# A ten-deep query ring, a K/V stage without the bf16 copy of x, and weight pieces dealt out anew

**Profile.** How to read it: one execution, slowest core, us unless ns; L and a number is a source line. 1 busy time by engine, 2 the same in 40 slices (tenths; PEclk the granted TensorE clock), 3 DMA queues, 4 the chain that set the end, 5 groups by cost and what they waited for, 6 DMA issues and landing times.

```text
span 6059.5 us, 90538 instructions; the slowest of 8 cores (6036.9 to 6059.5 us)
## 1 busy us (share of the span) xinstructions
PE 5635.7 (93%) x26000; PEld 2500.9 (41%) x26000; DVE 3909.2 (65%) x4421; ACT 3321.0 (55%) x3651; POOL 441.0 (7%) x809
## 2 busy tenths in 40 slices
PE   6989879899999999799999997999999979999996
PEld 2444334344444444244444442444444424444442
DVE  7454455488887666756667778666677786664544
ACT  5554455588886555655555556555555565552110
POOL 0122222000000000100000000000000000000001
PEclk9999889999999999999999999999999999999998
DMA  8999999433333222434433333344334333335533
GB/s 275 267 287 286 289 302 278 111 94 96 83 98 115 90 94 89 150 118 134 153 118 130 132 125 132 123 134 154 117 131 132 124 132 125 132 134 171 174 111 132
DMA packets 297851, 919.57 MB, mean 152 GB/s; under 512 B 39840, under 2 KB 40096, under 8 KB 273312
## 3 DMA queue, kind: packets, MB, share of 16 engines
q1 hardware_dynamic: 239184, 705.07, 37.3%
q0 software_dynamic: 58192, 208.72, 11.0%
HBM read 773.12 MB, written 208.67 MB: 162 GB/s over the span
## 4 chain that ended last, share of the span: by engine, by line
PE 69%; DVE 5%; ACT 4%; issue 4%; DMA 0%; DVEq 0%; ACTq 0%; SPq 0%; POOL 0%; POOLq 0%
PE PS L1134 42%; PE PS L1187 13%; PE PS L1174 12%; ACT A L1208 3%; DVE A L1284 1%; DVE A L1446 1%; DVE A L1436 1%; DVE A L1433 1%; DVE A L1450 1%; PE PS L1140 0%; PE PS L1141 0%; ACT A L1222 0%; DMA A<-KS 0%; PE PS L1137 0%; PE PS L1145 0%
## 5 line engine op out<-in xcount | busy, mean ns | idle before, releaser
L1208 ACT ACTIVATE A<-PS,A 128x1024 bf16<-128x1024 f32 x2048 | 2258.6, 1112 | 1502.4 <-PE PS L1174 1314.8
L1134 PE MATMUL PS<-A 128*128 128x512 bf16 x12544 | 3035.7, 380 | 33.8 <-ACT A L1254 15.8
L1284 DVE TENSOR_TENSOR A<-A 128x1024 f32<-128x1024 f32 x1536 | 1841.9, 1221 | 293.4 <-ACT A L1208 275.1
L1134 PEld LDWEIGHTS PS<-A 128*128 128x128 fp8e4 (+1 forms) x12544 | 1229.6, 98 | 1532.8 <-issue 73.0
L1187 PE MATMUL PS<-A 128*128 128x512 bf16 x4096 | 1227.7, 381 | 161.7 <-ACT A L1208 158.7
L1174 PE MATMUL PS<-A 128*128 128x512 bf16 x4096 | 1227.9, 382 | 3.0 <-DMA A<-KS 3.0
L1187 PEld LDWEIGHTS PS<-A 128*128 128x128 bf16 x4096 | 381.2, 98 | 703.7 <-issue 297.2
L1174 PEld LDWEIGHTS PS<-A 128*128 128x128 bf16 x4096 | 401.7, 98 | 494.4 <-issue 20.5
L480 DVE TENSOR_REDUCE A<-A 128x128 f32<-128x1024 f32 x256 | 310.7, 1220 | 381.8 <-DMA A<-wq 212.9
L369 PE MATMUL PS<-A 128*128 128x512 bf16 x2048 | 478.8, 395 | 37.5 <-ACT A L282 35.7
L372 PE MATMUL PS<-A 128*128 128x512 fp8e4 x2048 | 458.3, 383 | 22.6 <-ACT A L282 18.8
(11 more groups left out here) (90 smaller groups left out, 2380.7 us busy)
## 6 DMA issues: line engine op xcount, KB each, us to landing
A<-WBS SPq DMA_DIRECT2D x128, 1056.0 KB, 5.5
A<-x SPq DMA_DIRECT2D x384, 256.0 KB, 10.3
A<-wq SPq DMA_DIRECT2D x128, 512.0 KB, 14.0
A<-wo SPq DMA_DIRECT2D x128, 512.0 KB, 13.3
A<-WQS SPq DMA_DIRECT2D x128, 512.0 KB, 3.8
A<-WOS SPq DMA_DIRECT2D x128, 512.0 KB, 3.4
RF<-A POOLq DMA_DIRECT2D x192, 256.0 KB, 4.8
A<-RF SPq DMA_DIRECT2D x192, 256.0 KB, 2.8
```

The source lines that it names most:

```text
L1134: last = t.matmul(out, W[:, j, :], rhs, start=(j == 0), stop=(j == x.n - 1))
L1208: s.activation(tk.pt[g % 4], c.ps[:, 1024 * (g % 2):1024 * (g % 2) + 1024], AF.Exp, bias=c.negu[:, i % 2:i % 2 + 1]).then_inc(tk.ex, 1)
L1284: v.tensor_tensor(tk.acc[p % 2], tk.acc[p % 2], tk.pt[g % 4], ALU.add).then_inc(tk.ac, 1)
```

**Old kernel.**

| | us |
|---|---|
| median of three runs | 6066.2 |
| lowest | 6059.53 |
| profiled execution | 6061.03 |
| its span, slowest core | 6059.5 |

**Task.**

```python
# x: (4, 4096, 4096), 32 heads, 8 K/V heads, head dim 128
def bitnet_linear(x, weight, scale):
    s = maximum(mean(abs(weight), axis=1), 1e-8)
    return einsum('bsi,oi->bso', x, sign(weight)) * (s * scale)
q, k, v = (bitnet_linear(x, w, sc) for w, sc in qkv)         # k, v: 8 heads, repeated 4 times
att = softmax(q @ k.T / sqrt(128)) @ v
x = layernorm(x + bitnet_linear(att, o_weight, o_scale))
gate = top2_softmax(x @ gate_w.T)                            # 8 experts
ffn = x @ base_w.T + base_b + 2 * sum_e gate[e] * (x @ A[e].T) @ B[e]   # rank 16
x = layernorm(x + ffn)
```

**Modification.** The K/V block no longer stores x in bf16 (XB) nor casts the LoRA factors; at the turn of a query tile GpSimd loads the tile's x from the f32 input, cast on the way, and at the start of the token block it casts the LoRA factors straight into place. The pieces become 35 in each of the groups 1 to 6 and 46 in the last (before: 38 in each, the last with what remained), and in ScalarE's and VectorE's order they come after the evacuations of the same step. The scaled queries and their score bounds get ten buffers instead of two, and `lead` says how many heads ahead the plan projects: in the layer norm heads of a tile it rises from 2 to 9, and then falls to 2 again.

```diff
+RUN = 10
-    c.XB = scr("XB", [3, 128, 16384])
-    c.LBS = scr("LBS", [128, 4096])
-    W_EACH = 38
+    W_EACH, W_ALL = 35, 256
     def pieces(self, gi, k):
-        a = 64 + self.W_EACH * (gi - 1)
-        return range(min(a + self.W_EACH * k // 16, 328), min(a + self.W_EACH * (k + 1) // 16, 328))
+        a = self.W_EACH * (gi - 1)
+        n = self.W_EACH if gi < NG - 1 else self.W_ALL - a
+        return range(64 + a + n * k // 16, 64 + a + n * (k + 1) // 16)
...
 def kv_act(c, kv, s):
-            for n in kv.pieces(gi, k):
-                take_w(n)
             if 1 <= k <= 8:
                 square_k(gi, k - 1)
             elif k >= 10 and k % 2 == 0:
                 evac_v(gi, k - 9)
+            for n in kv.pieces(gi, k):
+                take_w(n)
...
 def kv_dve(c, kv, v):
-            for n in kv.pieces(gi, k):
-                piece(n)
             if 1 <= k <= 8:
                 evac_k(gi, k - 1)
...
                 norm_max(gi, k - 5)
+            for n in kv.pieces(gi, k):
+                piece(n)
...
 def kv_pool(c, kv, g):
-    def store_x(gi):
-        for j in range(4):
-            g.wait_ge(kv.xc, 32 * gi + 8 * j + 8)
-            g.dma_start(c.XB.ap()[GROUPS[gi] - 1, :, j * 4096:j * 4096 + 4096],
-                        kv.XG[gi % 2][:, 8 * j:8 * j + 8, :].rearrange("p a b -> p (a b)")
-                        ).then_inc(kv.xs, 16)
...
 class Plan:
+    def lead(self, q, u):
+        if q == 0:
+            return 1 if u < 28 else 2
+        a = 15 if q == 1 else 13
+        if u < a:
+            return 2
+        if u < 19:
+            return 2 + 7 * (u - a + 1) // (19 - a)
+        return 2 + max(0, 7 * (30 - u) // 11)
     def order(self):
-            if i + 1 < last:
-                at = 0
-                if u == 31:
-                    at = len(todo) // 2
-                todo.insert(at, ("Q", (i + 1) // 32, i + 1))
+            heads = list(range(nq, max(nq, min(i + self.lead(q, u) + 1, last))))
+            nq += len(heads)
+            turn = any(h % 32 == 0 for h in heads)
+            others = len(todo)
+            for j, h in enumerate(heads):
+                at = others * j // len(heads) + j
+                if h % 32 == 0:
+                    at = max(at, len(todo) // 2)
+                todo.insert(at, ("Q", h // 32, h))
             total = sum(self.LEN[k] for k, _, _ in todo)
             if total <= 40:
-                first, end = (5, 13) if u == 31 else (0, 13)
+                first, end = (5, 13) if turn else (0, 13)
...
 class Tok:
-        self.qt = [c.b16(r + 18432 + 1024 * j, 512) for j in range(2)]
+        self.qt = [c.b16(r + (18432 + 1024 * j if j < 2 else 31744 + 1024 * j), 512) for j in range(RUN)]
...
 def tk_sp(c, tk, pl, sy):
-        elif what == "X":
-            sy.wait_ge(tk.fu, pl.done("Q", n - 1, 32 * n - 1))
-            sy.dma_start(c.XG[:, 8 * x:8 * x + 8, :].rearrange("p a b -> p (a b)"),
-                         c.XB.ap()[n - 1, :, x * 4096:x * 4096 + 4096]).then_inc(tk.xl[x], 16)
...
 def tk_pool(c, tk, pl, g):
-    g.dma_start(c.WBS.ap()[:, :, 4096:4224], c.LBS.ap().rearrange("p (a b) -> a p b", a=32)
-                ).then_inc(tk.ll, 16)
+    for j in range(4):
+        g.dma_start(c.LAS.ap()[:, j * 1024:j * 1024 + 1024], c.lat.ap()[j, :, :]).then_inc(tk.ll, 16)
+        g.dma_start(c.WBS.ap()[8 * j:8 * j + 8, :, 4096:4224].rearrange("a p b -> p a b"),
+                    c.lbt.ap()[j, :, :].rearrange("p (a b) -> p a b", a=8)).then_inc(tk.ll, 16)
...
+        elif tok[0] == "M" and tok[3] == 32 and pl.fills[tok[1]].x in (31, 63, 95) \
+                and pl.fills[tok[1]].kind == "Q":
+            qt = (pl.fills[tok[1]].x + 1) // 32
+            g.wait_ge(tk.fu, pl.comp[tok[1]])
+            for j in range(4):
+                g.dma_start(c.XG[:, 8 * j:8 * j + 8, :],
+                            c.x.ap()[qt, 8 * j:8 * j + 8, :, :].rearrange("a p b -> p a b")
+                            ).then_inc(tk.xl[j], 16)
```

More of the change, by code:

```diff
@@ L120, in declare @@
     c.nm = f32(k + 2628, 1)
-    c.negu = f32(k + 2632, 2)
     c.lg = f32(k + 2640, 32)
@@ L129, in declare @@
     c.w8x = b16(k + 3312, 512)
-    assert k + 4336 + 64 <= 212800
+    c.negu = f32(k + 4400, RUN)
+    assert k + 4400 + 4 * RUN <= 212800
     c.PS = st.enter_context(nc.psum_tensor("PS", [128, 4096], F32))
@@ L156, in __init__ @@
         self.wqb = [c.f8(r + 1024 * j, 1024) for j in range(4)]
-        self.wlb = [c.b16(r + 4096 + 2048 * j, 1024) for j in range(2)]
         self.tmp = c.f32(r + 8192, 512)
@@ L188, in __init__ @@
         self.vs = sems(c, "kv_vstore", 2)
-        self.lst = sems(c, "kv_lora_store", 2)
-        self.xs = sem(c, "kv_xstore")
         self.nk = sem(c, "kv_nk")
     def pieces(self, gi, k):
-        a = 64 + self.W_EACH * (gi - 1)
-        return range(min(a + self.W_EACH * k // 16, 328), min(a + self.W_EACH * (k + 1) // 16, 328))
+        a = self.W_EACH * (gi - 1)
+        n = self.W_EACH if gi < NG - 1 else self.W_ALL - a
+        return range(64 + a + n * k // 16, 64 + a + n * (k + 1) // 16)
     def tiles(self, gi):
-        return [t for t in range(64) if gi and self.W_EACH * (gi - 1) <= 4 * t + 3 < self.W_EACH * gi]
+        return [t for t in range(64) if gi and self.group_of(t) == gi]
     def group_of(self, t):
-        return (4 * t + 3) // self.W_EACH + 1
+        return min((4 * t + 3) // self.W_EACH + 1, NG - 1)
     def misc(self, gi, what, j=0):
@@ L231, in load_w @@
             sy.wait_ge(kv.ws, n - kv.NW + 1)
-            sy.wait_ge(kv.wabs, min(n - kv.NW + 1, 320))
+            sy.wait_ge(kv.wabs, n - kv.NW + 1)
         k = n - 64
@@ L239, in load_w @@
             src = c.wq.ap()[k // 4, k % 4, :, :]
-        elif k < 256:
+        else:
             src = c.wo.ap()[k // 4 - 32, k % 4, :, :]
[L242 to L245, removed]
         sy.dma_start(kv.wst[n % kv.NW], src).then_inc(kv.wl[n % kv.NW], 16)
@@ L271, in cast_x @@
             s.wait_ge(kv.out, 16 * (gi - 1))
-            if GROUPS[gi - 2] in (1, 2, 3):
-                s.wait_ge(kv.xs, 64 * GROUPS[gi - 2])
         s.activation(kv.XG[gi % 2][:, dc, :], kv.xst[n % kv.NX], AF.Copy).then_inc(kv.xc, 1)
@@ L286, in take_w @@
         m = n - 64
[L287 to L297, removed]
+        if m >= 4:
+            s.wait_ge(kv.wst_done[m % 4], dma_no(m - 4, 4))
+        s.activation(kv.wqb[m % 4].rearrange("p (d j o) -> p d j o", d=4, j=2),
+                     src.rearrange("p (d o j) -> p d j o", d=4, j=2),
+                     AF.Sign, saturate=False).then_inc(kv.ws, 1)
     def square_k(gi, ko):
@@ L471, in piece @@
         m = n - 64
-        if m >= 256:
-            return
         tl, q = m // 4, m % 4
@@ L580, in store_w @@
         g.wait_ge(kv.ws, n + 1)
[L581 to L588, removed]
+        dst = c.WQS if m < 128 else c.WOS
+        g.dma_start(dst.ap()[m // 4 % 32, :, (m % 4) * 1024:(m % 4) * 1024 + 1024],
+                    kv.wqb[m % 4]).then_inc(kv.wst_done[m % 4], 16)
     def store_k(gi, ko):
@@ L615, in kv_pool @@
     for gi in range(1, NG):
-        if GROUPS[gi] in (1, 2, 3):
-            store_x(gi)
         for k in range(16):
@@ L630, in kv_pool @@
         g.wait_ge(kv.vs[j], dma_no(14 + j, 2))
-        g.wait_ge(kv.lst[j], dma_no(6 + j, 2))
-    g.wait_ge(kv.xs, 64 * 3)
 class Fill:
@@ L751, in order @@
         self.whole("N", 0, 0)
+        nq, norms = 1, []
         self.toks.append(("S", 0))
@@ L758, in order @@
             first, end = 0, 16
-            if i + 1 < last:
-                at = 0
-                if u == 31:
-                    at = len(todo) // 2
-                todo.insert(at, ("Q", (i + 1) // 32, i + 1))
+            heads = list(range(nq, max(nq, min(i + self.lead(q, u) + 1, last))))
[7 more added lines that the diff above has]
+                todo.insert(at, ("Q", h // 32, h))
             total = sum(self.LEN[k] for k, _, _ in todo)
             if total <= 40:
-                first, end = (5, 13) if u == 31 else (0, 13)
+                first, end = (5, 13) if turn else (0, 13)
             done, at, cur, pos = 0, 0, None, 0
-            n_step = None
             for p in range(NP):
@@ L774, in order @@
                     self.whole("D", (i - 1) // 32, i - 1)
-                if n_step == p:
-                    self.whole("N", (i + 1) // 32, i + 1)
+                while norms and (norms[0][0] <= g or p == 15 and norms[0][1] == i + 1):
+                    h = norms.pop(0)[1]
+                    self.whole("N", h // 32, h)
                 if stats and p == 6:
@@ L791, in order @@
                         if self.fills[cur].kind == "Q":
-                            n_step = min(p + 2, 15)
+                            norms.append((g + 2, self.fills[cur].x))
                         elif self.fills[cur].kind == "G":
@@ L1018, in tk_loads @@
         out.append((at["V", g] if i else -1, "V", n, 0))
-    for qt in range(1, NQT):
-        for j in range(4):
```

(24 more changed lines are left out.)

**Estimate beforehand.** The prediction took full DMA engines to bound the K/V block, and exponentials waiting behind VectorE to idle TensorE in the layer norm heads. It summed 6066 - 75 (K/V) - 90 (run-ahead) + 35 (x load) = 5936 us, between 5860 and 6015.

**Effect.** New time over old: 0.970, so faster.

The changed kernel runs in 5874 to 5883 us, the kernel before in 6059 to 6066 us: a ratio of 0.970, 95% interval 0.9685 to 0.9716. Executions in which one die ran at a lower clock, three of six for each kernel, are left out of this, and the medians over all six (5926.93 and 6281.47 us) are not compared. The profiled execution took 5882.59 us, with a span of 5881.1 us on its slowest core.

The account below looks back on a forecast made before the run.

Parts of the forecast that it names:

- The gain of the run-ahead: Layer norm heads of tiles 1 to 3: seven Q projections a tile moved in, 30 of 48 us counted three times, 90 us.
- the loss from the load of x: Tile turns: x reads twice the bytes, stalling TensorE some 25 us at the first, about 5 at each later; 35 us.
- the K/V term: K/V block: 18.9 MB fewer transfers give 65 us, pieces moved into the last group perhaps 25 more; taken as 75 us.
- this 18: Layer norm heads: VectorE and ScalarE take on the moved queries' norms and evacuations, so only 30 of 48 us count.
- 25 us for pieces moved into the last group: K/V block, last group: moved pieces use part of the 0.38 of DMA time free there, perhaps 25 us.
- TensorE's own work: K/V block: 512 matmuls or 110 us a group, close behind the transfers' 115 us.
- The 22 us of the LoRA factors: K/V block: 6.3 MB of LoRA loads and stores dropped, part of the 18.9 MB counted as 65 us.

**Why the prediction had the direction right, and where it was short.**

The forecast was 5936 us, 130 below 6066; the kernel runs in 5874 to 5883, some 183 below. The direction, both sources of the gain and the one loss were right. The gain of the run-ahead was put too low and the loss from the load of x too high, and the K/V term came near partly by luck.

- **The main cause is the run-ahead: Q projections moved out of heads in which TensorE is full into the layer norm heads, in which it idles.** It is worth 127 us of the 186 by which the median core's span fell, by cutting both traces at the same heads; with the ten query buffers kept but the run-ahead held at two heads, the kernel took 6008 to 6012 us, some 130 more. The prediction had 90 us here: 48 us of matmuls a tile, less 18 for the work that follows a projection. The step that failed is this 18: that VectorE and ScalarE, busy 72 to 84 and 58 to 72 us of 100, "take on the norms and evacuations of those queries, so those heads get longer. I count 30 of the 48". The heads did get longer, but by 8, 6 and 6 us; the tiles gave 38, 40 and 50 us, the last with eight projections moved instead of seven. TensorE's idle time in these heads fell from 46 to 49 us a tile to 15 or 16 (the time in which no matmul runs). That VectorE and ScalarE were busy 72 to 84 and 58 to 72 us of 100 meant room for seven queries; they are busy up to 86.6 and 74.6 afterwards.
- **The clock is a part that the prediction left out.** In the layer norm heads the granted clock was 0.93, 0.91 and 0.97 in the stretches that it quoted; TensorE waited in them for the exponentials, and over the whole kernel these waits fell from 158.7 us in 141 to 68.7 us in 86. With the projections in between the clock is 1.00 in the same kind of stretch, so the matmuls that were there already got cheaper too. As an estimate, the time in these heads times the share of the clock that was not granted is 12, 5 and 5 us in the tiles 1 to 3 before and 2, 0 and 0 now (medians of the cores), which makes the clock at most some 20 of the 127 us. No run measured it by itself.
- **The K/V block: 75 us forecast, 81 measured; the cause was right, and the number is near partly by luck.** Transfers at 290 GB/s set its pace, more than TensorE or the order of the work. The forecast had 65 us for the bytes of the stores of x (12.6 of the 18.9 MB, so 43 us) and of the LoRA factors (22 us), and 25 us for pieces moved into the last group, and took 75 because TensorE's own work comes next. With the bf16 copy of x stored again and read by nothing, the block takes 42 us more; with 38 pieces in six groups instead of 35, 35 us more. With only the old order of pieces and evacuations, which the forecast did not price, it takes 12 us more. (They add up to 89, so they overlap by some 8.) The 22 us of the LoRA factors were not there to be gained: their pieces lay in the last group, where the transfers had room, and with the same 28 weight pieces that group takes 110.6 us without them where it took 109.5 with them. They made room for the pieces that were moved there, which the forecast counted by themselves; no run put them back. The forecast had named TensorE's own work, 110 us a group, as the next limit: the groups 1 to 7 now take 108 to 115 us, with TensorE busy 96 to 100 us of 100, while the transfers are still full. Both limits lie close together.
- **The load of x at the turn of a tile: 35 us forecast, about 20 measured (15, 3.6 and 1.7 us at the three turns, medians of the cores).** The mechanism was right for the first turn: 13.3 us of waits for x and matmuls at half the clock after them; with x loaded from a bf16 copy there, the last four heads take 100.7 us instead of 112 to 120. The forecast had 25 us there, and took 8.4 to 31.2 us as the landing times before; but the 31.2 belongs to the stores of the copy, and its loads landed after 8.4 to 16.5 us. The f32 loads now land in 13.3 to 40.3. The other 4.5 us that tile 0 lost are a projection that the plan puts there and takes out of tile 3. At the later turns, with 5 us each in the forecast, no wait for x shows: the projections from old and new x lie far enough apart. What is lost there comes by a path that the forecast did not have, stores of F rows that GpSimd issues behind the loads and that land only after up to 31.5 us; with a bf16 copy loaded by SyncE instead, the last four heads of these tiles take 149 us on every core, against up to 157.

The sum by what was measured is 6049 - 81 - 127 + 18 + 4 = 5863 us, in spans of the median core; the losses at the later turns are within the 127, and the last 4 are the tail and the O heads. Against the range of 5860 to 6015 us, the measured 5874 to 5883 us lie at the lower end.

A wait can be named after the wrong engine. The largest TensorE wait of the old K/V block is put down to VectorE, 75.3 us in five waits, and the change reorders just those VectorE instructions. Yet the old order with lighter transfers has 13.3 us of it, and the new order with the store of x back has 42.0 us. VectorE's work for TensorE stood in its order behind weight pieces, and VectorE waited for these to land: 2.76 and 1.50 us for two of them within one such wait of TensorE.

**What to carry to other kernels.**

Where stages alternate between an engine that is full and the same engine idle, look for work whose inputs are ready early, give its results buffers, and move it into the idle stage: busy shares of 72 to 84% on the engines that hold that stage up left room for it. The Trainium skill, "Perfetto Trace Analysis", section "Optimization Strategy", says that in kernels with several regimes interleaving them may improve performance; here that was worth 127 us, for 22 moved projections with some 151 us of matmuls. In a stage bound by transfers, count bytes for each group and compare them with the compute of the same group, and lay the work so that no group exceeds it; the engine that a wait names may itself be waiting for a transfer. Before a load is moved to another engine's queue, look at what else that engine issues right behind it, and who waits for that.

**What the runs showed of the hardware that was not expected.**

A DMA by GpSimd that reads f32 and writes bf16 on the way lands a quarter of x (2.1 MB read), four of them issued in a row, in 13.3 us at the least, 26.1 at the median and 40.3 at the most; the bf16 load by SyncE of the same quarter (1.05 MB) took 8.4, 12.2 and 16.5 in the kernel before. Twice the bytes read cost 2.1 times the median and 2.4 times the longest; the cast and the engine differ too, and were not tested apart. A store that GpSimd issued 9.5 us after the last of these loads landed after 31.5 us, within 1 us of that load; with the loads on SyncE, in the kernel before, no such store took over 8.9 us on any core. And full transfers did not slow TensorE by themselves: in the K/V block it ran 474 matmuls in 100 us beside a DMA share of 1.00 at 293 GB/s.
